# Latent attention issued two groups of heads ahead, and a last layer with turned scales and a rounded sign product

### What does this kernel compute?

```python
def _L0_attn_ref(x, ...):              # second layer: 32 heads
    q = _rmsnorm(x @ wq_a.T, q_a_ln_w) @ wq_b.T      # 128 latents, then 64 + 64 per head
    ckv, k_pe = split(x @ wkv_a.T)                   # 32 latents, 64 turned
    kv = _rmsnorm(ckv, kv_a_ln_w) @ wkv_b.T          # keys 64, values 128 per head
    q_pe, k_pe = rope(q_pe), rope(k_pe)
    scores = where(causal, q_full . k_full * softmax_scale, min)
    return (softmax(scores) @ v) @ wo.T

def _L1_ffn_ref(x, weight, bias, gate_w, in_channel_scale, out_channel_scale):   # last layer
    routing = softmax(x @ gate_w.T)                  # 128 x 8
    in_scale = routing @ in_channel_scale
    out_scale = routing @ out_channel_scale
    return x * in_scale @ sign(weight).T * out_scale + bias
```

### What does the change do?

In the second layer the three engines' lists are put in another order: queries are made two groups ahead and transposed one group ahead of the scores, the probabilities are transposed before the projection of the group before, and the latents of a group follow in the same pass. The output weights come in eight loads of 1 MB (four heads each) through four slots, the first two of them before the cross attention has ended. The query latents are transposed unnormed, their norm being applied later (in the copy of the non-rotated part and in the rotation), and `absorbed(1)`, two more products and the second query group stand before the loop. The third expert's second weights are loaded without a wait of their own. In the last layer the input scales come out turned and multiply the turned input, the scaled input is split in two rounded parts (`f_hi`, `f_lo`) that are both multiplied with the signs, the softmax's division moves to the end, and output and final store go in two halves of 256 columns.

```diff
-        WO_SLOTS = 10
-        where[0] = attn_base
-        m_wo = place("m_wo", [P, WO_SLOTS, D])
-        m_pT = place("m_pT", [P, 2, 512])
-        where[0] += 2048
-        m_aT = place("m_aT", [P, 2, TOK])
-        where[0] += 2048
-        m_u = place("m_u", [P, 8, TOK])
+        m_wo = place("m_wo", [P, 4, 4, D], at=attn_base + 1024)
+        m_u = place("m_u", [P, 4, TOK], at=pt_base - 2048)
         where[0] = scores_base
         m_wqn = place("m_wqn", [P, 16, P])
         m_wqpe = place("m_wqpe", [P, NHEAD * 64])
@@ -368,6 +361,8 @@
         where[0] = pt_base
         m_q = place("m_q", [TOK, 2, 4, 96])
         m_qT = place("m_qT", [P, 2, 512])
+        m_pT = place("m_pT", [P, 2, 512])
+        m_aT = place("m_aT", [P, 2, TOK])
...
             for j in range(4):
                 sp.dma_start(m_lnw[32 * j:32 * j + 32, 1:2], a["m_lnkv"]).then_inc(sem("m_wa_in"), 16)
+            for q in range(2):
+                mla_wo_load(sp, q)
 
         def mla_second_loads(sp):
 
...
+        def mla_wo_load(sp, q):
+            sp.dma_start(m_wo[:, (q + 2) % 4], a["m_wo"][4 * q * P:4 * (q + 1) * P, :].rearrange("(j p) n -> p j n", p=P)
+                         ).then_inc(sem(f"m_wo_in{q % 4}"), 16)
+
         def mla_sync(sp):
             sp.wait_ge(cross[0].sem("pv"), attended["pv"])
-            for h in range(NHEAD):
-                if h >= WO_SLOTS:
-                    sp.wait_ge(*reach("m_wo_used", h - WO_SLOTS + 1))
-                sp.dma_start(m_wo[:, h % WO_SLOTS, :], a["m_wo"][h * P:(h + 1) * P, :]
-                             ).then_inc(sem(f"m_wo_in{h % WO_SLOTS}"), 16)
-                if h == WO_SLOTS:
+            for q in range(2, QUADS):
+                if q >= 4:
+                    sp.wait_ge(*reach("m_wo_used", 4 * (q - 3)))
+                mla_wo_load(sp, q)
+                if q == 3:
                     moe_small_loads(sp)
...
+            absorbed(1)
             pe.wait_ge(*reach("m_wkv_in", 32))
             products(0)
...
-            absorbed(1)
             products(2)
+            pe.wait_ge(*reach("m_raw", 1))
+            pe.transpose(banks[:, 1, 0:P], m_a[:, 0:P], ident).then_inc(sem("m_aT_full"), 1)
             products(3)
+            q_up(0)
+            products(4)
             pe.wait_ge(*reach("m_a_ready", 1))
-            pe.transpose(banks[:, 1, 0:P], m_a[:, 0:P], ident)
             pe.transpose(banks[0:96, 1, P:2 * P], m_a[:, P:224], ident).then_inc(sem("m_aT_full"), 1)
-            q_up(0)
+            products(5)
+            queries(0)
+            q_up(1)
             for n in range(QUADS + 2):
-                if n >= 2:
-                    latents(n - 2)
-                if n < QUADS:
-                    queries(n)
-                if n + 1 < QUADS:
-                    q_up(n + 1)
                 if n < QUADS:
                     scores(n)
+                if n < 2:
+                    products(6 + n)
+                if n + 2 < QUADS:
+                    q_up(n + 2)
+                if n + 1 < QUADS:
+                    queries(n + 1)
+                if 1 <= n <= QUADS:
+                    turn_probs(n - 1)
                 if n >= 2:
                     project(n - 2)
-                if 0 <= n - 1 < QUADS:
-                    turn_probs(n - 1)
-                if n < QUADS - 4:
-                    products(n + 4)
+                if 1 <= n <= QUADS:
+                    latents(n - 1)
 
...
+            def queries(n):
+                act.wait_ge(*reach("m_qT_full", n + 1))
+                if n >= 2:
+                    act.wait_ge(*reach("m_s_full", n - 1))
+                nc.scalar.activation(m_qT[0:96, n % 2, :], banks[0:96, 3, :], ACT.Copy).then_inc(sem("m_qT_ready"), 1)
 
             absorbed(0)
-            ln_act(act, 1)
+            absorbed(1)
             act.wait_ge(*reach("m_wa_in", 96))
             product(0)
+            ln_act(act, 1)
             product(1)
             act.wait_ge(*reach("m_latent", 1))
+            nc.scalar.activation(m_a[:, 0:P], banks[:, 0, 0:P], ACT.Copy).then_inc(sem("m_raw"), 1)
             nc.scalar.activation(m_rot[:, 0], banks[:, 0, 0:P], ACT.Square,
                                  accum_out=ln[:, 12:13]).then_inc(sem("m_sq"), 1)
             nc.scalar.activation(m_rot[:, 1, 0, :], banks[:, 0, P:P + 32], ACT.Square,
                                  accum_out=ln[:, 13:14]).then_inc(sem("m_sq"), 1)
-            absorbed(1)
+            act.wait_ge(*reach("m_aT_full", 1))
+            nc.scalar.activation(m_aT[:, 0, :], banks[:, 1, 0:P], ACT.Copy, scale=m_lnw[:, 0:1]
+                                 ).then_inc(sem("m_aT_ready"), 1)
             product(2)
             product(3)
-            act.wait_ge(*reach("m_aT_full", 1))
-            nc.scalar.activation(m_aT[:, 0, :], banks[:, 1, 0:P], ACT.Copy, scale=m_lnw[:, 0:1])
+            nope(0)
+            act.wait_ge(*reach("m_aT_full", 2))
             nc.scalar.activation(m_aT[0:64, 1, :], banks[0:64, 1, P:2 * P], ACT.Copy)
             nc.scalar.activation(m_aT[64:96, 1, :], banks[64:96, 1, P:2 * P], ACT.Copy,
                                  scale=m_lnw[64:96, 1:2]).then_inc(sem("m_aT_ready"), 1)
-            nope(0)
-            for n in range(QUADS + 2):
-                if n >= 2:
-                    act.wait_ge(*reach("m_u_full", 4 * (n - 1)))
-                    nc.scalar.activation(m_u[:, n - 2, :], banks[:, 0, 0:P], ACT.Copy).then_inc(sem("m_u_ready"), 1)
-                if n < QUADS:
-                    act.wait_ge(*reach("m_qT_full", n + 1))
-                    if n >= 2:
-                        act.wait_ge(*reach("m_s_full", n - 1))
-                    nc.scalar.activation(m_qT[0:96, n % 2, :], banks[0:96, 3, :],
-                                         ACT.Copy).then_inc(sem("m_qT_ready"), 1)
+            product(4)
+            queries(0)
+            nope(1)
+            product(5)
+            for n in range(QUADS + 1):
+                if n + 2 < QUADS:
+                    nope(n + 2)
                 if n + 1 < QUADS:
-                    nope(n + 1)
-                if 0 <= n - 1 < QUADS:
+                    queries(n + 1)
+                if n:
                     act.wait_ge(*reach("m_pT_full", n))
                     if n >= 3:
                         act.wait_ge(*reach("m_u_full", 4 * (n - 2)))
@@ -1241,14 +1256,19 @@
                         nc.scalar.activation(m_p[:, n % 3, h, :], m_p[:, n % 3, h, :], ACT.Exp,
                                              bias=m_st[:, 0, 4 * n + h:4 * n + h + 1],
                                              accum_out=m_st[:, 1, 4 * n + h:4 * n + h + 1]).then_inc(sem("m_exps"), 1)
-                if n < QUADS - 4:
-                    product(n + 4)
-
-        def rotate(dve, even, odd, first, second, heads, count):
+                if n:
+                    act.wait_ge(*reach("m_u_full", 4 * n))
+                    if n >= 5:
+                        act.wait_ge(*reach("m_out_part", n - 4))
+                    nc.scalar.activation(m_u[:, (n - 1) % 4, :], banks[:, 0, 0:P], ACT.Copy).then_inc(sem("m_u_ready"), 1)
+                if n < 2:
+                    product(6 + n)
+
...
+            rotate(dve, banks[:, 0, 160:224:2].unsqueeze(1), banks[:, 0, 161:224:2].unsqueeze(1),
+                   m_a[:, 128:160].unsqueeze(1), m_a[:, 160:192].unsqueeze(1), 1, 0)
             rsqrt_dve(dve, ln[:, 14:16], ln[:, 16:18], ln[:, 18:20])
-            nc.vector.tensor_scalar(m_a[:, 0:P], banks[:, 0, 0:P], ln[:, 16:17], None, ALU.mult)
-            nc.vector.tensor_scalar(m_a[:, 192:224], banks[:, 0, P:P + 32], ln[:, 17:18], None, ALU.mult)
-            rotate(dve, banks[:, 0, 160:224:2].unsqueeze(1), banks[:, 0, 161:224:2].unsqueeze(1),
-                   m_a[:, 128:160].unsqueeze(1), m_a[:, 160:192].unsqueeze(1), 1, 0).then_inc(sem("m_a_ready"), 1)
-            dve.wait_ge(*reach("m_a_ready", 1))
+            nc.vector.tensor_scalar(m_a[:, 192:224], banks[:, 0, P:P + 32], ln[:, 17:18], None,
+                                    ALU.mult).then_inc(sem("m_a_ready"), 1)
 
...
-                if n + 1 < QUADS:
-                    turn_queries(n + 1)
...
+                if n + 2 < QUADS:
+                    turn_queries(n + 2)
...
-            pe.wait_ge(*reach("f_routing", 1))
-            pe.transpose(banks[0:8, 1, 0:P], f_r[:, 8:16], ident).then_inc(sem("f_rT_full"), 1)
+            pe.wait_ge(*reach("f_exp", 1))
+            pe.transpose(banks[0:8, 1, 0:P], f_r[:, 0:8], ident).then_inc(sem("f_rT_full"), 1)
             pe.wait_ge(*reach("f_rT_ready", 1))
             pe.wait_ge(*reach("f_scale_in", 32))
-            for k in range(2):
-                pe.matmul(banks[:, 2 + k, :], f_rT[:], f_scale[:, k, :], start=True, stop=True
-                          ).then_inc(sem("f_scales"), 1)
-            pe.wait_ge(*reach("f_scaled", 1))
             for c in range(DC):
-                mm = pe.transpose(banks[:, 4, c * P:(c + 1) * P], f_xs[:, c * P:(c + 1) * P], ident)
```

(126 more changed lines are left out.)

### Where does the old version spend its time?

One profiled execution on the slowest core, in us unless ns is written; L12 is line 12 of the kernel. 1 busy time (PEld: TensorE's weight loads), 2 busy tenths in 40 slices (PEclk: granted clock), 3 DMA queues, 4 the chain that ended last, 5 costly groups with the idle time before them and its releaser, 6 DMA issues.

```text
span 1237.4 us, 16967 instructions
## 1 busy us (share of the span) xinstructions
PE 1158.6 (94%) x5864; PEld 850.7 (69%) x5864; DVE 744.7 (60%) x1377; ACT 602.6 (49%) x1219; POOL 445.1 (36%) x359
## 2 busy tenths in 40 slices
PE   6999999999998777999999999999999779999996
PEld 6966667866663456697677677767864677878772
DVE  5376684366687363346545654664567667878782
ACT  5364463454564353135333523443345267878761
POOL 0054363344465000005332533343256026565650
PEclk9999999999999898999999999999999899999997
DMA  8012022022015653201201120220017268889810
GB/s 283 1 35 77 23 73 68 1 69 68 10 35 198 206 181 121 68 9 52 69 9 60 43 69 9 69 77 19 9 35 280 99 251 300 298 295 299 281 35 8
DMA packets 73423, 129.71 MB, mean 105 GB/s; under 512 B 6632, under 2 KB 17131, under 8 KB 73084
## 3 DMA queue, kind: packets, MB, share of 16 engines
q1 hardware_dynamic: 73340, 128.63, 31.2%
HBM read 128.29 MB, written 0.33 MB: 104 GB/s over the span
## 4 chain that ended last, share of the span: by engine, by line
PE 85%; DVE 6%; ACT 5%; issue 2%; DMA 1%; POOL 1%; SPq 0%; POOLq 0%; DVEq 0%; ACTq 0%
PE banks L758 17%; PE banks L492 13%; PE banks L493 12%; PE banks L494 12%; PE banks L1546 5%; PE banks L777 4%; PE banks L687 4%; PE banks L1606 4%; PE banks L1586 2%; PE banks L1571 1%; PE banks L1572 1%; PE banks L1576 1%; PE banks L1346 1%; DVE s_conv L1839 1%; PE banks L1363 1%
## 5 line engine op out<-in xcount | busy, mean ns | idle before, releaser
L1022 POOL TENSOR_TENSOR total<-total,scores 128x512 f32<-128x512 f32 x239 | 311.1, 1302 | 258.0 <-ACT scores L849 245.1
L947 DVE TENSOR_TENSOR top<-top,banks 128x512 f32<-128x512 f32 x248 | 170.2, 686 | 221.5 <-ACT scores L844 219.4
L844 ACT ACTIVATE scores<-banks 128x512 f32<-128x512 f32 x264 | 157.3, 596 | 270.5 <-PE banks L494 268.5
L758 PE MATMUL banks<-scores,values 128*128 128x512 f32 x528 | 264.0, 592 | 2.5 <-ACT scores L849 2.5
L849 ACT ACTIVATE scores<-scores 128x512 f32<-128x512 f32 x264 | 165.0, 629 | 63.4 <-DVE scores L963 60.7
L963 DVE TENSOR_TENSOR scores<-scores,banks 128x512 f32<-128x512 f32 x264 | 176.1, 679 | 1.5 <-PE banks L746 1.5
L492 PE MATMUL banks<-q_hi,k_hi 128*128 128x512 f32 x264 | 164.5, 623 | 1.8 <-DVE q_lo L862 1.1
L758 PEld LDWEIGHTS banks<-scores,values 128*128 128x128 f32 x528 | 98.9, 188 | 44.8 <-issue 14.9
L492 PE MATMUL banks<-wv_hi,ctx_hi 128*128 128x256 f32 x392 | 122.7, 313 | 1.9 <-DVE x L1002 1.9
L1783 POOL TENSOR_TENSOR gate_lo<-s_w,gate_hi 128x512 fp32r<-128x512 f32 x64 | 93.4, 1491 | 68.6 <-ACT gate_hi L1726 68.6
L493 PE MATMUL banks<-wv_lo,ctx_hi 128*128 128x256 f32 x392 | 110.8, 283 | 0.0
(11 more groups left out here) (267 smaller groups left out, 1902.4 us busy)
## 6 DMA issues: line engine op xcount, KB each, us to landing
s_w<-s_in SPq DMA_DIRECT2D x36, 1024.0 KB, 5.5
ring<-Wq SPq DMA_DIRECT2D x64, 256.0 KB, 4.5
ring<-Wo SPq DMA_DIRECT2D x64, 256.0 KB, 2.8
s_w<-s_out SPq DMA_DIRECT2D x16, 1024.0 KB, 5.5
m_wo<-m_wo SPq DMA_DIRECT2D x32, 256.0 KB, 4.6
s_acum<-acum_rows SPq DMA_DIRECT2D x16, 512.0 KB, 6.0
e_w<-e_w SPq DMA_DIRECT2D x6, 1024.0 KB, 10.3
ring<-Wk SPq DMA_DIRECT2D x12, 256.0 KB, 3.7
```

What stands on the lines that cost most here:

```text
L758: pe.matmul(banks[:, OUT_BANKS[g % 2], :], values[:, tile, kv * P:(kv + 1) * P], scores[:, u % SLOTS, :], start=(tile == 0), stop=(tile == ...
L844: nc.scalar.activation(scores[:, u % SLOTS, :], banks[:, u % SCORE_BANKS, :], ACT.Copy).then_inc(self.sem("s_kept"), 1)
L947: ins = nc.vector.tensor_tensor(top[:], top[:], s, ALU.max)
L1022: ins = nc.gpsimd.tensor_tensor(total[:], total[:], s, ALU.add)
```

### What were the times without the change?

| | |
|---|---|
| median of 3 runs | 1237.45 us (1236.78 to 1237.49) |
| profiled execution, its own time | 1239.2 us |
| its span in the profile | 1237.4 us |
| mean granted TensorE clock | 0.979 |
| PE busy / on the chain that ended last | 94% / 85% |
| DVE, ACT busy | 60%, 49% |
| window 396 to 471 us, latent attention, PE busy | 55.1 of 75 us |
| granted clock at 396-416, 416-425, 425-437, 437-471 us | 1.00, 0.62, 1.00, 1.00 |
| window 1217 to 1235 us, last layer, granted clock | 0.56 |

### What was expected?

No engine is full where the change acts; order of issue and waits set the time. Loop 8.4, ahead of it 4 and last layer 5.5 sum to 18 us less: 1219.5 us, range 1214 to 1226.

### Did it help?

Run time went down by 1.6%.

The changed kernel takes 1217.61 us (median of 4 runs, 1216.31 to 1219.44) against 1237.47 us for the kernel before: a ratio of 0.9842, 95% interval 0.9825 to 0.9859, or 19.9 us less.

A forecast was written before the change was run, and what follows sets the result against it.

The forecast's parts named there:

- The rival: Attention loop, copy-moved run: gain comes from two products made ahead and full clock; period within 0.1 us of 4.05; no chance given.
- what stays in the ring is the exponentials, the reciprocal and three passes, 4.0 us, and with waits 4.5: Attention loop: with queries ahead, exponentials 1.7, reciprocal 0.2, three VectorE passes of 0.69 each; 4.5 us a group, from 5.70.
- 8.4 us were forecast for the loop: Attention loop: seven steps, each 1.2 us shorter, 8.4 us less.
- The ring: Attention loop: the forecast's circle of waits left after the change, exponentials on ScalarE, then reciprocal, divide, mask and maximum on VectorE.
- early loads should take away most of the 5.56 us wait: Ahead of the attention loop: early loads remove most of a 5.56 us chain wait for output weights.
- a forecast of 4: Ahead of the loop: net 4 us less, after about 1.5 us back for `absorbed(1)`, added products and query group.
- Forecast 5.5 us: Last layer: net 5.5 us less from rounded sign product, dropped transpose and copy, smaller VectorE steps and halved last additions.
- 3.2, 1.7 and 1.2 less, 0.4 back: Last layer: sign product 3.2, transpose with copy 1.7, VectorE steps and last additions 1.2 less; output scales' matmul 0.4 back.
- the 3.4 forecast: Last layer's sign product: 16 rounded matmuls of 256 columns cost 3.4 us at the low clock, in place of 6.64.
- The feared other side: First attention and loop: early weights delay its last loads, loop keeps 5.7 us a group, about 1241 us; slower, chance 0.02.

### Why was the prediction right?

**Main cause.** Of the 19.9 us the largest part, 10.9 us between two profiles, is the loop of the latent attention: from the first to the last of eight groups it takes 28.35 us in place of 39.30 us, 4.05 us a group in place of 5.61. It comes from the places of a few steps in the engines' lists. With nothing changed but ScalarE's copy of the next queries, put behind the exponentials again, the period was 5.55 us and the kernel took 1227.95 us; with nothing but VectorE's rotation put in front of the mask again, 5.5 us and 1227.46 us; both leave the work per group as it is. So TensorE's work alone does not set the pace. In the kernel before it was one ring: exponentials, ScalarE's copy of the turned queries (0.49 us), TensorE's scores, projection and turned probabilities (1.16, 0.86, 0.45), and ScalarE's copy of those. With queries transposed one group ahead that copy and the scores are out of it. The rival, that products made ahead of the loop bring the gain, keeps a small part. The four steps before that had a product in ScalarE's list took 5.67 to 5.90 us, the three without 5.31 or 5.32, together 2.08 us; in the changed kernel one such step is left, 4.60 us against 3.96 on average for the others, or 0.64 us. Read from these two traces, about 1.4 of the 10.9 us are products made ahead; no run isolates that.

**The step "what stays in the ring is the exponentials, the reciprocal and three passes, 4.0 us, and with waits 4.5".** The 4.0 was right, the added half microsecond was not. The rotation runs wholly under the exponentials: VectorE's idle time in the middle groups was 0.15 to 0.2 us, and after a first step of 4.60 us the measured period was 3.93 to 4.01 us. 8.4 us were forecast for the loop and 10.9 measured; the forecast also set out from 5.70 us a group, read over three groups, where all seven steps average 5.61. The ring was named only in part: copy of the turned probabilities and maximum end within 0.03 us of each other, and the middle groups also fill TensorE, whose seven steps add up to 4.08 us.

**The step "early loads should take away most of the 5.56 us wait".** This step failed, and that its size came out, 4.3 us for a forecast of 4, was luck. The 5.56 us on the chain were the flight of a load, under which TensorE worked on: it stood idle for weights for 0.70 us. In the changed kernel a load of 6.90 us is still on the chain, and TensorE stands idle for weights for 1.12 us. With the two early loads issued late again the kernel took 1217.84 us (one run), and the stretch from the cross attention's last output matmuls to the first exponentials 26.4 us, against 25.2 to 25.8 in four executions with early loads and 29.5 before: some 1 us of the gain is theirs. The traces show two things for the rest. First, the first query group no longer stands behind the fourth product: in the kernel before its first matmul started at 416.81 us, after the product that had waited for its weights until 414.20 us; now it starts at 411.81 us. Second, the clock. Before, TensorE was busy for 2.1 of the 4 us from 413 to 417 us; at 417 us the granted clock fell to 0.50, the lower of its two levels, and stayed there until 423 us, 0.62 over 416 to 425 us. After, it was 1.00. The query group's first matmuls, before and after:

```profile
416.81 1.09 PE banks L1100 x2
```

```profile
416.73 0.43 PE banks L1100 x2
```

Five chain pieces of two query groups and one set of transposes took 3.88 us before and 2.11 after, so some 1.8 of the 4.3 us are clock. That split, and the gain by order, are read from two traces and no run isolates them. The Trainium skill, page "TensorE: Matmul & The Clock Gate", section "What's actually happening", says that the clock has two states, 1.2 and 2.4 GHz, and that idleness brings the lower one; the traces here agree, with 0.50 and 1.00 as the ends of what is granted.

**The last layer.** Forecast 5.5 us, measured 5.6 us between the two traces, and 6.1 us when its old form alone was put back (1223.74 us). The mechanism holds, and the total fits better than its terms, which as written (3.2, 1.7 and 1.2 less, 0.4 back) make 5.7 us and not 5.5. The product takes 3.72 us for the 3.4 forecast and so gives 2.9 us; transpose and copy (1.7 us) are gone; the small VectorE steps and the last additions give 0.9 us, not 1.2; and nothing came back, since the output scales' matmul stood before the product already (scales 3.77 us before, 3.78 after). But the rounding's own share is smaller than the difference of the two products: with the product in f32 and all else as changed the stretch was only 1.8 us longer (one run), because the clock rose to 1.00 in its last 1.65 us.

**The feared other side.** The way to end slower, at about 1241 us, was that the early weights hold up the first attention while the loop keeps its 5.7 us a group. Neither showed. The 2 MB of early weights did queue ahead of the first attention's last four weight loads, which took 8.1 us to land instead of 5.0, but the chain there did not move: the last read of the values ended within 0.2 us of where it did before.

**The sum.** 8.4 + 4 + 5.5 = 18 us were forecast, 19.9 us measured. The three parts make 20.8 us between the two profiles. Another 1.7 us came up in the stages between, 746.4 us before and 744.7 after, 0.9 of it in the experts' first 32 matmuls (6.28 us before, 5.37 after). That is mostly scatter: in the six variants of the changed kernel those stages took 744.7 to 746.1 us, and the 32 matmuls, where the trace groups them, 5.30 to 6.78 us.

### What carries over to other kernels?

Where three engines pass a tile round, write the ring down with every step in front of its wait in each engine's list, and ask of each copy or rotation whether it can stand behind the long step instead of before it; one step of 0.5 us in the wrong place cost 1.5 us a group here, because another engine's list hung on it. Try such moves together as well as alone, since two that each cost 1.5 us cost 5 when they closed a third ring, 1.6 of it by a lower clock. A long load on the chain says little of what its removal brings: look at how long the engine stood idle for it (0.70 us of 5.56 here), and ask which later steps stand behind it in the list without needing it.

### What did the runs show of the hardware that was not expected?

The granted clock turns a wait into a longer one. With ScalarE's copy and VectorE's rotation both moved back TensorE waited mostly 2.2 to 3.7 us a group for the queries' copy, and 5.2 us once; the granted clock was 0.57 to 0.84 over the loop, scores and query group took 3.4 us in three of the groups where at full clock they take 1.8, and the kernel ended 14 us behind the one before. The Trainium skill, page "TensorE: Matmul & The Clock Gate", section "HAM oscillation — how this bites in real kernels", tells of the same fall and rise in a loop that waits for DMA each turn; here it came from waits for ScalarE and VectorE.

The clock also explains part of the scatter: after the same 2.07 us of idleness in the tail of the loop one execution went on at full clock and another at half, 1.5 us apart. And a longer product may live to see the clock rise: with the sign product in f32 TensorE ran without a pause from 1204.1 us, the clock rose at 1211.5 us, and the second half took 1.65 us where the first took 3.9 (one run). The rounded product, busy since 1204.0 us, ended at 1211.49 us on the low clock.
